# Group 0's z turned by VectorE squares and DMAs, GpSimd for two weight halves and centring, in a two-layer graph attention kernel

## The edit

For group 0 (z of turn 0) the 12 TensorE transposes are gone. VectorE transposes 32 x 32 squares of z into a new tile, one instruction for each graph, and 16 DMAs of 48 KB, eight issued by SyncE and eight by GpSimd, carry the squares to their places in hT_full. ScalarE reads them there for the high halves and then turns hT_full into its rectified form in place; VectorE subtracts with permuted columns. Group 1 is still turned by TensorE. The first projection of turns 2 and 3 takes the low half of the turned z in its last pass instead of its second. The low halves of three layer 1 weights are made by GpSimd instead of VectorE, and GpSimd centres the raw linear weight of layer 1, which ScalarE and VectorE did as they split it; the statistics for the centring of weight and bias move forward in VectorE's order of turn 1, and the ScalarE copies of turn 1 are reordered.

```diff
--- before.py
+++ after.py
...
@@ -27,11 +27,15 @@
     DDOF = (H / (H - 1.0)) ** 0.5
...
+    SQUARE = 32
+    SIDES = 128 // SQUARE
+    BLOCKED = H // SQUARE
+    MOVED_GROUPS = range(1)
     HI, LO = 0, 1
 
     PASSES = ((HI, HI), (HI, LO), (LO, HI))
 
-    WEIGHTS_LAST = ((HI, HI), (LO, HI), (HI, LO))
+    LATE_LOW = ((HI, HI), (LO, HI), (HI, LO))
 
...
@@ -149,6 +154,14 @@
 
         def context_bank(t, b):
             return bank[:, LAST_CONTEXT[b] if t == LAST else 3 + b]
+
+        def moved(b_in_run):
+
+            return b_in_run.rearrange("p (s b q) -> p s b q", s=SIDES, b=GROUP)
+
+        def columns(by_batch):
+
+            return by_batch.rearrange("p (b s q) -> p s b q", b=GROUP, s=SIDES)
 
...
-
         VECS = 16 * 2
         ROWS = 16 * 3
 
 
         OUT_PARTS = ((out_done, 1, 0, 0, 2), (out_done, 2, 0, 2, 4), (out_done, 3, 1, 0, 2))
         STORES = len(OUT_PARTS) + 4
+
+        MOVES_SP = ((0, 0), (0, 1), (0, 2), (0, 3), (1, 0), (1, 1), (1, 2), (1, 3))
+        MOVES_POOL = ((3, 0), (3, 1), (3, 2), (3, 3), (2, 0), (2, 1), (2, 2), (2, 3))
+
+        def move_out(side, f):
+
+            return hT_full[f * SQUARE:(f + 1) * SQUARE, :, side * 128:(side + 1) * 128]
+
+        def move_in(side, f):
+
+            return z_blocks[side * SQUARE:(side + 1) * SQUARE].rearrange(
+                "p (c f) b q -> p f c (b q)", c=CH)[:, f]
 
...
@@ -296,6 +321,12 @@
             for n in range(RAWS + 1, len(WEIGHTS)):
                 sp.wait_ge(weight_lo[n - RAWS], 1)
                 load_raw(n)
+            for g in MOVED_GROUPS:
+                sp.wait_ge(z_blocked, GROUP * (g + 1))
+                if g:
+                    sp.wait_ge(zturn_lo, CH * g)
+                for side, f in MOVES_SP:
+                    sp.dma_start(move_out(side, f), move_in(side, f)).then_inc(z_moved_sp, 16)
             for done, count, g, first, end in OUT_PARTS:
                 sp.wait_ge(done, count)
                 if (g, first) == (1, 0):
...
@@ -332,11 +363,8 @@
                     pe.wait_ge(ctx_normed_dve, 2 * (g + 1))
 
 
-                if c != 1:
-                    if g == 0 and c == 0:
-                        pe.wait_ge(xturn_lo, GROUP * GROUPS)
-                    else:
-                        pe.wait_ge(zturn_full, CH * (g - 1) + CH if c == 0 else CH * g + 1)
+                if c == CH - 1:
+                    pe.wait_ge(zturn_full, CH * g + 1)
                 for b in range(GROUP):
                     mm = pe.transpose(z_turn_bank(c)[:, b * S:(b + 1) * S], z[g][:, b, c * 128:(c + 1) * 128],
                                       ident[:, :])
...
@@ -361,7 +389,7 @@
                 else:
                     pe.wait_ge(project_lo, blocks_done(t, k, first) - 3)
                 i = 0
-                for ws, hs in PASSES:
+                for ws, hs in LATE_LOW if t > 1 and k == 0 else PASSES:
                     if k == 0 and hs == HI and ws == HI:
                         wait_hT(t, HI)
                     if k == 0 and hs == LO:
...
@@ -568,13 +596,11 @@
                     if k == early:
                         context(t - 1, 2)
                         context(t - 1, 3)
-                    if layer_of(t - 1) == 0 and k >= 3 + early:
+                    if t > 1 and k >= 3 + early:
                         z_turn(group_of(t - 1), k - 3 - early)
                 linear(t, 0)
-                if t == 1:
-                    z_turn(group_of(t - 1), 1)
                 scores(t, 0)
-                if layer_of(t - 1) == 0:
+                if t > 1:
                     z_turn(group_of(t - 1), CH - 1)
                 linear(t, 1)
                 scores(t, 1)
...
@@ -653,13 +675,23 @@
                 act.activation(z[1][:, b, :], x_in[1][:, b, :], ACT.Identity, bias=x_shift[:, b:b + 1],
                                scale=x_rstd[:, 1, b:b + 1]).then_inc(x_normed, 1)
 
+            def z_moved_high(g, c):
+                act.wait_ge(z_moved_sp, 16 * len(MOVES_SP) * (g + 1))
+                act.wait_ge(z_moved_pool, 16 * len(MOVES_POOL) * (g + 1))
+                act.activation(columns(hT[g][HI][:, c, :]), moved(hT_full[:, c]), ACT.Relu, bias=b_col[:, c:c + 1],
+                               scale=a_col[:, c:c + 1]).then_inc(zturn_hi, 1)
+
+            def z_moved_full(g, c):
+
+                act.wait_ge(zturn_hi, CH * g + c + 1)
+                act.activation(hT_full[:, c], hT_full[:, c], ACT.Relu, bias=b_col[:, c:c + 1],
+                               scale=a_col[:, c:c + 1]).then_inc(zturn_full, 1)
+
             def z_turn(g, c):
-                act.wait_ge(zturn_mm, CH * g + c + 1)
+                act.wait_ge(zturn_mm, c + 1)
                 act.activation(hT[g][HI][:, c, :], z_turn_bank(c), ACT.Relu, bias=b_col[:, c:c + 1],
                                scale=a_col[:, c:c + 1]).then_inc(zturn_hi, 1)
-                if g:
-
-                    act.wait_ge(zturn_lo, CH * (g - 1) + c + 1)
+                act.wait_ge(zturn_lo, c + 1)
...
@@ -764,27 +796,35 @@
                 early = 2 if t == 1 else 1
                 for k in range(early + 2):
                     project(t, k)
-                    if k == 1:
+                    if (t, k) == (1, 1):
                         weight(t + 3)
                 for b in range(2):
                     normalise(t - 1, b)
                 for k in range(early + 2, BLOCKS):
                     project(t, k)
-                    if layer_of(t - 1) == 0 and k >= 3 + early:
+                    if t > 1 and k >= 3 + early:
                         z_turn(group_of(t - 1), k - 3 - early)
-                if t == 1:
-                    z_turn(group_of(t - 1), 1)
                 linear(t, 0)
                 exponent(t, 0)
                 linear(t, 1)
-                if layer_of(t - 1) == 0:
+                if t > 1:
                     z_turn(group_of(t - 1), CH - 1)
                 exponent_high(t, 0)
+                if t == 1:
+                    for c in range(CH):
+                        z_moved_high(t - 1, c)
                 exponent(t, 1)
-                linear(t, 2)
-                exponent_high(t, 1)
+                if t == 1:
+                    for c in range(CH):
+                        z_moved_full(t - 1, c)
+                    exponent_high(t, 1)
+                    linear(t, 2)
+                else:
+                    linear(t, 2)
+                    exponent_high(t, 1)
                 linear(t, 3)
                 if t == 1:
+                    weight(len(WEIGHTS) - 1)
                     act.wait_ge(bias_centred, 1)
                     act.activation(bias_halves[:, :], bias_row[:, LAYERS - 1, :], ACT.Copy).then_inc(bias_hi, 1)
             for k in range(BLOCKS):
...
@@ -893,6 +928,24 @@
                                          in0=x_turn_bank(g, b)[:, 0:H].rearrange("p (c s) -> p c s", c=CH), scalar=0.0,
                                          in1=hT[g][HI][:, :, own].bitcast(f32), op0=ALU.max,
                                          op1=ALU.subtract).then_inc(xturn_lo, 1)
+
+            def z_block(g, b):
+
+                if b < 2:
+                    dve.wait_ge(ctx_normed_act, 2 * g + b + 1)
+                else:
+                    dve.wait_ge(ctx_normed_dve, 2 * g + b - 1)
+                if g:
+                    dve.wait_ge(z_moved_sp, 16 * len(MOVES_SP) * g)
+                    dve.wait_ge(z_moved_pool, 16 * len(MOVES_POOL) * g)
+                dve.transpose(z_blocks[:, :, b, :], z[g][:, b, :].rearrange("p (j q) -> p j q", q=SQUARE)
+                              ).then_inc(z_blocked, 1)
+
+            def z_moved_low(g, c):
+                dve.wait_ge(zturn_hi, CH * g + c + 1)
+                dve.wait_ge(zturn_full, CH * g + c + 1)
+                dve.tensor_tensor(columns(hT[g][LO][:, c, :]), moved(hT_full[:, c]),
+                                  columns(hT[g][HI][:, c, :].bitcast(f32)), ALU.subtract).then_inc(zturn_lo, 1)
 
...
@@ -1124,7 +1177,6 @@
             linear_low(0, 2)
             x_turn(1, 3)
             linear_low(0, 3)
-            weight(3)
             dve.wait_ge(vec_loaded, VECS)
             score_mask(0, 0)
             score_add(0, 0)
...
@@ -1142,23 +1194,30 @@
                     project(t, k)
                 context_stats(t - 1, 0)
                 context_stats(t - 1, 1)
+                if t == 1:
+                    bias_centre()
                 project(t, early)
                 context_stats(t - 1, 2)
                 context_stats(t - 1, 3)
                 context_moments(t - 1, 0, GROUP)
+                if t == 1:
+                    weight_statistics(len(WEIGHTS) - 1, 0, 2)
                 project(t, early + 1)
                 context_scale(t - 1, 0, GROUP, t)
                 context_shift(t - 1, 0, GROUP, t)
                 for b in range(2, GROUP):
                     normalise(t - 1, b)
-                weight(t + 3)
+                if t - 1 in MOVED_GROUPS:
+                    for b in (2, 3, 0, 1):
```

(64 more changed lines are left out.)

## What the kernel has to compute

```python
h = jnp.maximum(_layernorm(x, axis=-1), 0.0)
for l in range(2):
    m_left = jnp.einsum('bsh,oh->bso', h, W_left[l])
    m_right = jnp.einsum('bsh,oh->bso', h, W_right[l])
    u_left = jnp.einsum('bih,bjh->bij', h, m_left) / temper
    u_right = jnp.einsum('bih,bjh->bij', h, m_right) / temper
    u = u_left * adj_tri + u_left * diag_mask + u_right * jnp.swapaxes(adj_tri, 1, 2)
    delta_exp_u = jnp.exp(u) * adj
    attention = delta_exp_u / (jnp.sum(delta_exp_u, axis=2, keepdims=True) + 1e-10)
    h_lin = jnp.einsum('bsh,oh->bso', h, W_lin[l]) + b_lin[l]
    ctx = jnp.matmul(attention, h_lin)
    h = jax.nn.relu(_layer_norm(ctx, ln_a[l], ln_b[l]))   # std with ddof=1, eps outside the root
return x + h
```

## Baseline

| | |
|---|---|
| time, median of 3 runs | 122.94 us (122.69 to 123.07) |
| span of the profiled execution, slowest core | 121.6 us |
| spans of the 8 cores | 120.4 to 121.6 us |
| TensorE matmul busy | 113.3 us (93%) |
| VectorE busy | 93.3 us (77%) |
| ScalarE busy | 62.6 us (51%) |
| GpSimd busy | 12.7 us (10%) |
| TensorE's share of the chain that ended last | 85% |

### One profiled run, no edit

How to read it: one execution, slowest core, us unless ns; L and a number is a source line. 1 busy time by engine, 2 the same in 40 slices (tenths; PEclk the granted TensorE clock), 3 DMA queues, 4 the chain that set the end, 5 groups by cost and what they waited for, 6 DMA issues and landing times.

```text
span 121.6 us, 1895 instructions; the slowest of 8 cores (120.4 to 121.6 us)
## 1 busy us (share of the span) xinstructions
PE 113.3 (93%) x675; PEld 102.8 (84%) x675; DVE 93.3 (77%) x224; ACT 62.6 (51%) x132; POOL 12.7 (10%) x31
## 2 busy tenths in 40 slices
PE   6887999999999999999999999999999999999910
PEld 6856888878988888999988888999999999999700
DVE  0676587999976668776699989664977989778882
ACT  4142448495946515665454649636465414544650
POOL 6045000000000020000000030000002200022071
PEclk9999999999999999999999999999999999999995
DMA  3999967987810000000000000000000030300303
GB/s 99 149 262 263 341 175 162 280 122 135 258 49 3 5 0 0 0 0 0 0 5 0 0 0 0 0 0 5 0 0 3 0 129 5 129 0 0 129 0 129
DMA packets 8472, 8.63 MB, mean 71 GB/s; under 512 B 1296, under 2 KB 8464, under 8 KB 8464
## 3 DMA queue, kind: packets, MB, share of 16 engines
q1 hardware_dynamic: 8176, 8.33, 26.7%
q10 hardware_dynamic: 288, 0.20, 0.5%
HBM read 6.95 MB, written 1.57 MB: 70 GB/s over the span
## 4 chain that ended last, share of the span: by engine, by line
PE 85%; DMA 6%; DVE 2%; SPq 2%; issue 1%; POOL 1%; ACT 0%; DVEq 0%; ACTq 0%
PE bank L374 41%; PE bank L416 17%; PE bank L474 14%; PE bank L544 7%; DMA w_raw<-_L_gnn_W_lin_turned_dram 6%; PE bank L424 2%; PE bank L341 2%; PE bank L324 2%; SPq L262 1%; SPq L270 1%; DVE bank L1048 1%; POOL c_root L1278 0%; DVE bank L1037 0%; DVE z L885 0%; DVE w L858 0%
## 5 line engine op out<-in xcount | busy, mean ns | idle before, releaser
L374 PE MATMUL bank<-hT,w 128*128 128x512 f32 (+1 forms) x270 | 53.4, 350 | 0.0
L374 PEld LDWEIGHTS bank<-hT,w 128*128 128x128 f32 x270 | 43.3, 188 | 6.3
L669 ACT ACTIVATE nT<-bank 128x512 fp32r<-128x512 f32 (+1 forms) x30 | 15.2, 511 | 15.9 <-PE bank L374 15.8
L416 PE MATMUL bank<-w,hT 128*128 128x384 f32 x117 | 22.4, 340 | 0.0
L906 DVE TENSOR_TENSOR nT<-bank,nT 128x512 fp32r<-128x512 f32 (+1 forms) x30 | 17.2, 578 | 4.6 <-ACT nT L669 4.1
L416 PEld LDWEIGHTS bank<-w,hT 128*128 128x128 f32 x117 | 19.9, 188 | 0.2 <-ACT hT L623 0.2
L474 PE MATMUL bank<-nT,hT 128*128 128x256 f32 x144 | 18.5, 284 | 0.0
L474 PEld LDWEIGHTS bank<-nT,hT 128*128 128x128 f32 x144 | 18.0, 191 | 0.0
L675 ACT ACTIVATE h_lin<-lin_full 128x384 fp32r<-128x384 f32 x15 | 7.8, 525 | 8.4 <-DVE lin_full L912 8.2
L544 PE MATMUL bank<-h_lin,expT 128*128 128x386 f32 (+1 forms) x48 | 10.2, 342 | 0.2 <-ACT h_lin L680 0.2
L912 DVE TENSOR_TENSOR lin_full<-bank,bias_row 128x384 f32<-128x384 f32 x15 | 8.2, 550 | 1.9 <-PE bank L416 1.9
(11 more groups left out here) (87 smaller groups left out, 123.0 us busy)
## 6 DMA issues: line engine op xcount, KB each, us to landing
x_in<-in_x_dram SPq DMA_DIRECT2D x8, 192.0 KB, 8.1
w_raw<-in_L_gnn_W_left_dram SPq DMA_DIRECT2D x2, 576.0 KB, 8.8
w_raw<-in_L_gnn_W_right_dram SPq DMA_DIRECT2D x2, 576.0 KB, 10.6
out_dram<-z SPq DMA_DIRECT2D x3, 384.0 KB, 2.5
w_raw<-_L_gnn_W_lin_turned_dram SPq DMA_DIRECT2D x3, 192.0 KB, 5.8
w_raw<-_L_gnn_W_lin_turned_dram SPq DMA_DIRECT2D x1, 576.0 KB, 12.3
adjT<-in_adj_turned_dram SPq DMA_DIRECT2D x2, 256.0 KB, 6.8
adj_in<-in_adj_dram SPq DMA_DIRECT2D x2, 256.0 KB, 8.6
```

The lines of the kernel that those rows point to most:

```text
L374: mm = pe.matmul(project_bank(k, first, end), w[ws][:, layer, m, o, c * 128:(c + 1) * 128], hT[g][hs][:, o, first * S:end * S], start=(i = ...
L416: mm = pe.matmul(linear_bank(t, b)[:, 0:H], hT[g][hs][:, c, b * S:(b + 1) * S], w[ws][:, layer, LIN, c, :], start=(i == 0 and not own_bias ...
L669: act.activation(nT[HI][:, c, first:end, m, :], project_bank(k, first, end).rearrange("p (b i) -> p b i", i=S), ACT.Copy).then_inc(project ...
```

## Timing with the edit

Slower: a run takes 0.95% more time than it did.

The change made the kernel slower: 124.0 us (123.88 to 124.9) against 122.81 us (122.47 to 123.07) for the kernel before, a ratio of 1.0095 with a 95% interval of 1.0061 to 1.013. The profiled execution's span is 122.2 us.

A forecast was written before the change was run, and what follows sets the result against it. TensorE was taken to bound the kernel from 11 to 115 us. Removed transposes won 1.32 us and a wait gave back 0.7 us, about 0.6 us net, so 122.4 us, range 121.6 to 125.2 us.

The forecast's parts named there:

- the price of a DMA issue: Moving group 0's squares: eight issues by SyncE at 0.42 us each, and 1.8 us to land, giving 55.9 us.
- the wait for the low halves: Turn 2's first projection: low halves ready near 62.0 us but wanted at 61.35 us, giving back about 0.7 us.
- the claim that work moved to GpSimd is off the chain: Work moved from VectorE and ScalarE to GpSimd is off the chain of waits and gives nothing by itself.
- The gain of 1.32 us: Group 0's TensorE transposes, three pieces of 0.44 us between 49.41 and 53.99 us, leave; 1.32 us at most is won.
- the forecast's 56.3 us: Estimated time when ScalarE is free of its first exponent's halves; three high copies of 0.76 us then end at 58.6 us.
- The strongest doubt: GpSimd takes about 1 us per issue, eight issues; TensorE idles about 5 us, time 126.6 us; slower overall had 0.33.
- the 0.63 us that the prediction allowed for it: VectorE's four square transposes after its normalisation: at most 0.63 us each, a normalisation's time, ending by about 50.7 us.

## Afterwards

### Why the prediction was wrong

The prediction took 1.32 us off for three groups of TensorE transposes, gave back 0.7 us for a wait on the low halves at turn 2's first projection, and forecast 122.4 us, about 0.6 us under the kernel before. Measured were 124.0 us against 122.81 us, a ratio of 1.0095 (1.0061 to 1.013): slower, where faster was forecast. Two of its steps failed, the price of a DMA issue, a term of the wait for the low halves, and the claim that work moved to GpSimd is off the chain; the gain was also a little smaller. Times "from the mark" are counted from ScalarE's copy of turn 1's last projection.

**The main cause.** The low halves of group 0's turned z come too late, at the end of a serial chain: squares, eight issues on each of two engines side by side, landing, three high copies, an exponent, three full copies on ScalarE, and three subtractions on VectorE, of which the last ends 0.8 us behind the full copies. TensorE waits for them in turn 2's first projection, which loses 1.32 us, more than the 0.99 us that the removed transposes had really won by then. A second wait of 0.55 us follows at group 1's transposes. Exchanging two ScalarE instructions took the second wait away and brought the kernel from 1.0095 to 1.0034 of before; leaving out two of the three full copies and two of the three subtractions as well, with all moves in place, removed the first wait too and brought it to 0.9928 (0.9913 to 0.9944), 121.94 us. The step from 1.0034 to 0.9928, about 1.3 us (1.5 us between the medians), is the price of the low halves. That run does less work on ScalarE and VectorE, 3.0 us in all, so it shows the price of the wait and not a kernel to use. With the transposes put back on TensorE and all else of the change kept, the kernel took 122.79 us, ratio 0.9984 (0.9951 to 1.0017): the loss comes with the moves, and the other parts alone cost nothing that can be told.

**The gain of 1.32 us: right in kind, short by a third of a microsecond.** By the start of turn 2 the changed kernel was 0.99 us ahead. Most of the rest went in turn 1: VectorE's squares (1.95 us) took the place of a 1.35 us weight subtraction ahead of its last two projection subtractions, and the first scores, which need these, ran 2.63 us instead of 2.39 us.

**The wait for the low halves: named, but mis-sized.** Forecast were 0.7 us; TensorE waited 1.07 us, and the context product behind the projection began 3.42 us after the projection's start instead of 2.10 us, 1.32 us later. Eight issues by SyncE were counted at 0.42 us each, after a load of whole rows; they took 0.59 to 0.71 us, and the last of the eight landed 6.6 us after the squares were done instead of 5.2 us. Over the eight cores ScalarE waited 0.39 to 0.88 us for the landing, so it was the landing that set the start of the high copies: 7.8 us from the mark, where the forecast's 56.3 us, in the trace of before, is 6.85 us. From there its full copies and VectorE's subtractions overlapped as forecast. No run shortened the issues alone. The wait's length also depends on the start of the projection, which is why the trace had to be read from a common mark: absolute times of two traces differ by 0.7 us here because the first loads landed at other times.

**The chain also began late.** VectorE ended its normalisation 0.80 us before the mark, in the kernel before 1.23 us before it, and the squares come right behind. The statistics of the bias had moved ahead of it, and in them a subtraction of 128 x 384, 0.42 us in the kernel before, took 1.39 us: it began at 41.48 us, inside a GpSimd subtraction on a weight (39.98 to 42.65 us). The chain of waits goes through it. The squares, quicker than allowed for, made up for this against the forecast, and with TensorE turning again the same delay cost nothing; no run took it out with the moves in place, so what it adds to the wait, by the chain up to 0.43 us, is not shown.

**The second wait: missing from the prediction.** It said that work moved to GpSimd is off the chain. GpSimd's low half of the last weight took 2.68 us, and VectorE's subtraction of the bias halves, 0.56 us in the kernel before, took 2.73 us: it began at 64.54 us, inside GpSimd's instruction (64.18 to 66.86 us), and ended 0.4 us behind it. VectorE reached the statistics of group 1 late by that, and TensorE stood 0.4 us before group 1's transposes. With the subtraction put ahead of GpSimd's work it took 0.56 us again, the wait was gone, and the kernel took 123.43 us. The Trainium skill, "SBUF — State Buffer", section "Who interferes with whom", says that a VectorE instruction with two SBUF inputs contends with a GpSimd instruction that reads SBUF, and that issue order decides who blocks. The trace agrees: both instructions read two SBUF tensors, and the one that started second ran 2.73 us instead of 0.56 us. The same hold was there when TensorE did the turning, and cost nothing: it lay 1.1 us earlier from the mark. So it became a wait only together with the moves.

**The strongest doubt was half right.** The prediction feared that GpSimd would need about 1 us for each of its eight issues, and gave 126.6 us for that; at some 0.6 us an issue, it added, the change comes out even. GpSimd's issues took 0.55 to 0.79 us, 0.55 us in the median, no longer than SyncE's 0.60 us, and landed in 2.0 us (SyncE's in 2.2 us). So the high price did not come, but one near 0.6 us did, on SyncE as well, where the forecast had 0.42 us. At the end of turn 2's first projection the change is then 0.33 us behind, not far from even; the second wait and the part outside the span make it plainly slower.

**Outside the span.** Runs with the 16 moves show 1.82 to 1.95 us, in one case 1.80 us, between the longest span and the device time; runs without show 1.67 to 1.79 us. About 0.15 us of the loss is there, and one load issued by GpSimd did not bring it. Its cause stays open. The sum is then 0.88 us inside the span (0.85 to 0.97 us over the eight cores) and 0.15 us outside, 1.0 us, against 1.17 us by the ratio, whose interval is 0.75 to 1.6 us.

### What to carry to other kernels

When work leaves the bounding engine, write down for each of its consumers when the last piece is wanted and by which chain it now comes, with every serial instruction of every engine on it; the gain is what is left after the latest of these. Moving work to an idle engine isn't free while it shares a path with a busy one: place the short instruction of the busy engine ahead of the long one of the idle engine, which here brought 2.73 us back to 0.56 us. Compare two traces from a mark inside the stage rather than from the start of the span.

### What the runs showed of the hardware

- A 48 KB move from SBUF to SBUF in runs of 512 B cost SyncE 0.59 to 0.71 us to issue, against 0.38 to 0.43 us for the first four loads of x (192 KB in rows of 1.5 KB), and landed 2.0 to 2.4 us after its issue; GpSimd issued the same moves in 0.55 to 0.79 us. The Trainium skill, "DMA: Bandwidth & Descriptors", section "Anatomy of one DMA — SWDGE (gpsimd) path", gives a fixed cost of about 2.0 us for a DMA of this path; GpSimd's median of 2.0 us to landing agrees with it.
- VectorE turned 128 x 384 float32 in squares of 32 in 0.54 us (four, overlapping, in 1.95 us), less than the 0.63 us that the prediction allowed for it.
- GpSimd added a column to 128 x 384 float32 in 1.24 to 1.28 us in the changed kernel, more than its two-tensor subtraction of the same shape (1.01 us). VectorE's subtraction of a column from that shape took 0.42 us, and 1.39 us while GpSimd worked on a weight.
